# All sums of sums of weights on VectorE, from round 9 on; token buffers of their own in the last layer

### Which function is being tuned?

```python
def _conn_dense(kernel_bool, x):
    return x @ jnp.where(kernel_bool, 1.0, -1.0)
h = jnp.concatenate([x, -x], axis=-1)
h = jax.nn.relu(s0 * _conn_dense(k0, h)) * 2      # 1024 (as 2048) -> 4096
h = jax.nn.relu(s1 * _conn_dense(k1, h)) * 2      # 4096 -> 4096
h = s2 * _conn_dense(k2, h)                       # 4096 -> 1024
...
xn = _layernorm(x)
out = x + attention(xn) + ffn(xn)
```

### Which lines change?

All four sums of a unit are made by VectorE, s3 straight after s1; GpSimd only loads and stores. The units begin after the second product of round 9 instead of round 10, with five units in rounds 10 and 11 and four in each later one; the last one-level sums are made earlier, some of them in rounds 5 and 6. Group 3 has eight token buffers of its own (xa6 to xa13), loaded during its two-level layer. For the other groups, the tokens of two tiles are loaded into another buffer than the one that collects, and are added with the attention; the first half's products start those two buffers rather than add to them. The wait before the one-level layer is split by product, and a copy that marked the end of an attention sum is gone.

```diff
 def xa_of(t, a, i):
-    return (i, (4, 5, 6, 7)[i] if t == NT - 1 else (4, 5, 0, 1)[i])[a]
+    return 6 + 4 * a + i if t == NT - 1 else (i, (4, 5, 0, 1)[i])[a]
+def apart(t, a, i):
+    return t < NT - 1 and a == 1 and i >= 2
+def xl_of(t, a, i):
+    return i if apart(t, a, i) else xa_of(t, a, i)
...
-_places = ((7, 3), (8, 0), (8, 1), (8, 3), (9, 0), (9, 1), (9, 3))
+_places = ((5, 3), (6, 3), (7, 3), (8, 0), (8, 1), (8, 3), (9, 0))
...
-for _r in range(10, 16):
-    for _i, _n in ((0, 3), (1, 1), (3, 2)):
+for _r in range(9, 16):
+    for _i, _n in ((0, 0 if _r == 9 else 3 if _r < 12 else 2), (1, 1), (3, 1)):
...
@@ TensorE, rounds
-            elif kind == "single" and x == 0:
-                te.wait_ge(s_r0, 16)
...
+                if kind == "single" and x == 0:
+                    if prod_ == "P1":
+                        te.wait_ge(s_r11, 16)
+                    elif prod_ == "P2":
+                        te.wait_ge(s_c21a, corners(r)[0])
+                    elif prod_ == "P6":
+                        te.wait_ge(s_r0, 16)
...
@@ VectorE, second(u)
             own(v.tensor_tensor(s1, a21, a22, op=OP.add, saturate=False))
+            own(v.tensor_tensor(s3, a11, a21, op=OP.subtract, saturate=False))
...
@@ add_attention
-            v.wait_ge(s_bx[x], 16 * (loads_before(t, a, x) + 1))
+            y = xl_of(t, a, i)
+            v.wait_ge(s_bx[y], 16 * (loads_before(t, a, y) + 1))
+            if apart(t, a, i):
+                own(v.tensor_tensor(o[:], o[:], xa[y][:], op=OP.add))
...
@@ round_last
+                if apart(t, a, 2 * c[1]) and h == 0:
+                    return nv
                 own(v.tensor_tensor(o, o, snap[si][q][:], op=OP.add))
...
-                v.scalar_tensor_tensor(o, banks[bk][q], cs, o, op0=OP.mult, op1=OP.add).then_inc(done, 1)
+                more = snap[{"P5": 2, "P3": 1}[prod_]][q][:] if apart(t, a, 2 * c[1]) and h == 0 else o
+                v.scalar_tensor_tensor(o, banks[bk][q], cs, more, op0=OP.mult, op1=OP.add).then_inc(done, 1)
...
@@ GpSimd, second(u)
-            g.tensor_tensor(d_b[b][:, 0:2048], din[b][:, 0:2048], din[b][:, 4096:6144],
-                            op=OP.subtract, saturate=False).then_inc(s_s3, 1)
...
@@ GpSimd, before_last
+            if t == NT - 1:
+                load_operands(t, 1)
             blocks_stored(blocks_before(t + 1))
             if t < NT - 1:
                 load_operands(t, 0)
-            else:
-                load_operands(t, 1)
-            for job in range(4):
-                load_xa(t, job)
+                for job in range(4):
+                    load_xa(t, job)
...
@@ GpSimd, rounds
-                    if (r, i) == (9, 3):
+                    if (r, i) == (9, 0):
                         units_stored(g, len(UNITS))
                         g.wait_ge(s_ifft, 4 * NST)
                         load_second(0)
...
                     load_operands(t, 0)
+                    for job in range(8):
+                        load_xa(t, job)
...
                     before_last(t)
-                    for job in range(4, 8):
-                        load_xa(t, job)
                     load_operands(t, 2)
```

More of the change, by code:

```diff
@@ L338, in build_nc @@
     s_pr = [sem(f"s_pr{i}") for i in range(2)]
-    s_bx = [sem(f"s_bx{i}") for i in range(8)]
-    s_ow = [sem(f"s_ow{i}") for i in range(8)]
+    s_bx = [sem(f"s_bx{i}") for i in range(14)]
+    s_ow = [sem(f"s_ow{i}") for i in range(14)]
     s_st = [sem(f"s_st{i}") for i in range(3)]
@@ L389, in build_nc @@
     s_r0 = sem("s_r0")
+    s_r11 = sem("s_r11")
     s_blk = sem("s_blk")
@@ L395, in build_nc @@
     s_s4 = sem("s_s4")
-    s_s3 = sem("s_s3")
     s_scales = sb("s_scales", [128, 16], F32)
@@ L500, in build_nc @@
                 (0, "op1", [128, 5 * 2048], F16, 20), (20, "xa4", [128, D], F32, 4),
-                *[(24 + 4 * i, f"xa{6 + i}", [128, D], F32, 4) for i in range(2)],
+                *[(24 + 4 * i, f"xa{12 + i}", [128, D], F32, 4) for i in range(2)],
+                *[(64 + 4 * i, f"xa{8 + i}", [128, D], F32, 4) for i in range(2)],
                 (88, "part0", [128, D], BF16, 2),
@@ L505, in build_nc @@
                 *[(108 + 4 * i, f"xa{2 + i}", [128, D], F32, 4) for i in range(2)],
+                *[(120 + 4 * i, f"xa{x}", [128, D], F32, 4) for i, x in enumerate((6, 7, 10, 11))],
                 (184, "op0", [128, 5 * 2048], F16, 20), (204, "part1", [128, D], BF16, 2))
@@ L538, in build_nc @@
     OP_AT = {"P1": 0, "P7": 0, "P5": 1, "P2": 2, "P4": 2, "P3": 3, "P6": 4}
-    xa, part_b = [lg[f"xa{i}"] for i in range(8)], [lg["part0"], lg["part1"]]
+    xa, part_b = [lg[f"xa{i}"] for i in range(14)], [lg["part0"], lg["part1"]]
     din, d_a, d_b = ([lh[f"{n}{i}"] for i in range(2)] for n in ("din", "da", "db"))
@@ L599, in outs_before, with outs_until @@
         return sum(xa_of(u, a, i) == x for u in range(t) for a in range(2) for i in range(4))
+    def outs_until(t, a, x):
+        return outs_before(t, x) + sum(xa_of(t, b, i) == x for b in range(a) for i in range(4))
     def loads_before(t, a, x):
-        return outs_before(t, x) + sum(xa_of(t, b, i) == x for b in range(a) for i in range(4))
+        return sum(xl_of(u, b, i) == x for u in range(t + 1) for b in range(2 if u < t else a) for i in range(4))
     def ops_before(t, n, b):
@@ L987, in _ @@
                 te.wait_ge(s_wr[c % RING], 16 * (c // RING + 1))
-                if kind == "double" and prod_ in jit:
+                if kind == "single" and x == 0:
[5 more added lines that the diff above has]
+                        te.wait_ge(s_r0, 16)
+                elif kind == "double" and prod_ in jit:
                     te.wait_ge(s_jit, nj + {"P5": 1, "P6": 2, "P7": 3, "P4": 4}[prod_])
@@ L1521, in second @@
             a11, a12, a21, a22 = (din[b][:, i * 2048:(i + 1) * 2048] for i in range(4))
-            s1, s2, s4 = d_a[b][:, 0:2048], d_a[b][:, 2048:4096], d_b[b][:, 2048:4096]
+            s1, s2 = d_a[b][:, 0:2048], d_a[b][:, 2048:4096]
+            s3, s4 = d_b[b][:, 0:2048], d_b[b][:, 2048:4096]
             v.wait_ge(s_dl[b], 16 * (u // 2 + 1))
@@ L1612, in add_attention @@
                                        op0=OP.mult, op1=OP.add))
-            own(v.scalar_tensor_tensor(o[:, 512:1024], pt[:, 512:1024], ninv[:, at:at + 1], o[:, 512:1024],
-                                       op0=OP.mult, op1=OP.add))
             v.wait_ge(s_dve, nv)
[L1616 to L1621, removed]
+            v.scalar_tensor_tensor(o[:, 512:1024], pt[:, 512:1024], ninv[:, at:at + 1], o[:, 512:1024],
+                                   op0=OP.mult, op1=OP.add).then_inc(s_pad, 1)
         def round_first(r, t, pair):
@@ L1644, in round_first @@
                     v.wait_ge(done, 2 * r + q + 1)
-                    own(v.tensor_scalar(dst[q], dst[q], 0.0, None, op0=OP.max))
+                    op = v.tensor_scalar(dst[q], dst[q], 0.0, None, op0=OP.max)
+                    if i == 0:
+                        op.then_inc(s_r11, 1)
+                    else:
+                        own(op)
                 spot(r, i)
+            v.wait_ge(s_r11, 16 * t + 2 * pair + 2)
             v.wait_ge(s_dve, nv)
@@ L1792, in round_last @@
             cs = s_scales[:, 15:16]
-            a, _ = STEPS[t][n]
+            a, h = STEPS[t][n]
             jobs = (2 * n, 2 * n + 1)
@@ L1798, in piece @@
                 x = xa_of(t, a, 2 * c[1] + q)
-                v.wait_ge(s_bx[x], 16 * (loads_before(t, a, x) + 1))
+                if not apart(t, a, 2 * c[1]):
+                    v.wait_ge(s_bx[x], 16 * (loads_before(t, a, x) + 1))
+                elif h == 0:
+                    v.wait_ge(s_ow[x], 16 * outs_until(t, a, x))
                 return xa[x][:, c[0] * 512:(c[0] + 1) * 512]
@@ L1824, in round_last @@
             v.wait_ge(s_c11, 2 * r + 2)
+            v.wait_ge(s_c22, 2 * r)
+            v.wait_ge(s_c12, 2 * r)
+            v.wait_ge(s_c21v, corners(r)[1])
             for job in jobs:
                 add_attention(t, job)
+            v.wait_ge(s_pad, 8 * t + 2 * n + 2)
             late = [collect((0, 1), 1, q) for q in range(2)]
@@ L1950, in load_second @@
                 g.wait_ge(s_s4, u - 1)
-                g.wait_ge(s_s3, u - 1)
             src = w1c.ap().rearrange("(f m) r p c -> m r p f c", f=2)[2 * grp + q, PROD_AT[p]]
@@ L1958, in second @@
             b = u % 2
-            g.wait_ge(s_dl[b], 16 * (u // 2 + 1))
-            if u >= 2:
-                g.wait_ge(s_db[b], 16 * (u // 2))
-            g.tensor_tensor(d_b[b][:, 0:2048], din[b][:, 0:2048], din[b][:, 4096:6144],
-                            op=OP.subtract, saturate=False).then_inc(s_s3, 1)
             dst = w1d.ap()[grp, PROD_AT[p]].rearrange("j p c -> p j c")[:, :, q * 2048:(q + 1) * 2048]
@@ L1967, in second @@
             g.wait_ge(s_s4, u + 1)
-            g.wait_ge(s_s3, u + 1)
             g.dma_start(dst[:, 2:4], d_b[b][:].rearrange("p (j c) -> p j c", j=2)).then_inc(s_db[b], 16)
@@ L2012, in load_xa @@
```

(14 more changed lines are left out.)

### Where does the old version spend its time?

How to read it: one execution, slowest core, us unless ns; L and a number is a source line. 1 busy time by engine, 2 the same in 40 slices (tenths; PEclk the granted TensorE clock), 3 DMA queues, 4 the chain that set the end, 5 groups by cost and what they waited for, 6 DMA issues and landing times.

```text
span 3051.9 us, 51590 instructions; the slowest of 8 cores (3022.2 to 3051.9 us)
## 1 busy us (share of the span) xinstructions
PE 2813.1 (92%) x17544; PEld 1706.4 (56%) x17544; DVE 2112.4 (69%) x3099; ACT 982.6 (32%) x1300; POOL 505.8 (17%) x580
## 2 busy tenths in 40 slices
PE   5999999998997777998999999899999998999978
PEld 2433444443443333443888864378888445888843
DVE  6478998875269996577566677756666685565656
ACT  6457999863310000331111124111111421111111
POOL 7211222210146553000000010000000000000010
PEclk9778999999998888999999999999999999999988
DMA  9566999933568885456655563865655466565675
GB/s 288 177 211 203 246 276 259 257 107 109 171 203 257 250 260 184 140 192 215 205 173 175 169 204 93 280 197 170 185 165 180 136 232 218 165 187 168 203 246 193
DMA packets 210015, 606.35 MB, mean 199 GB/s; under 512 B 53856, under 2 KB 55904, under 8 KB 204128
## 3 DMA queue, kind: packets, MB, share of 16 engines
q1 hardware_dynamic: 142784, 333.54, 36.6%
q0 software_dynamic: 63808, 257.98, 25.0%
q10 hardware_dynamic: 3168, 11.54, 1.3%
HBM read 445.69 MB, written 148.90 MB: 195 GB/s over the span
## 4 chain that ended last, share of the span: by engine, by line
PE 72%; DVE 13%; DMA 8%; issue 4%; ACT 2%; SPq 0%; DVEq 0%; ACTq 0%; POOL 0%; POOLq 0%
PE pd L961 31%; PE pd L939 12%; PE pd L840 9%; PE pd L971 9%; PE pd L947 7%; DVE da L1529 4%; PE pd L895 2%; DVE da L1527 2%; DMA out<-xa 2%; DMA xring<-x_extra 1%; DMA part<-partial_dram 1%; PE pd L871 1%; DMA ring<-w1c 1%; DMA xa<-x_own 1%; PE pd L756 1%
## 5 line engine op out<-in xcount | busy, mean ns | idle before, releaser
L1191 ACT ACTIVATE snap<-pd,s_scales 128x512 f32<-128x512 f32 x588 | 403.1, 687 | 1802.8 <-PE pd L961 843.3
L961 PE MATMUL pd<-jitP,ring 128*128 128x256 f16 x5376 | 595.9, 273 | 6.7 <-DMA ring<-w1c 6.7
L961 PEld LDWEIGHTS pd<-jitP,ring 128*128 128x128 fp8e4 x5376 | 526.6, 98 | 69.1 <-issue 7.4
L947 PE MATMUL pd<-r0P,ring 128*128 128x512 f16 x1792 | 399.8, 387 | 86.5 <-DVE stage L1669 81.4
L961 PE MATMUL pd<-r0P,ring 128*128 128x256 f16 x4032 | 448.5, 273 | 9.1 <-DVE v L1743 9.1
L971 PE MATMUL pd<-ring,op 128*128 128x512 fp8e4 x1792 | 406.7, 390 | 52.6 <-DVE xa L1812 31.4
L961 PEld LDWEIGHTS pd<-r0P,ring 128*128 128x128 fp8e4 x4032 | 394.1, 98 | 56.8 <-issue 10.6
L947 PEld LDWEIGHTS pd<-r0P,ring 128*128 128x128 fp8e4 x1792 | 177.7, 99 | 308.6 <-issue 105.5
L971 PEld LDWEIGHTS pd<-ring,op 128*128 128x128 f16 x1792 | 178.3, 100 | 280.0 <-issue 92.6
L939 PE MATMUL pd<-xr,ring 128*128 128x512 f16 x1024 | 232.6, 379 | 4.1 <-DVE stage L1739 4.1
L1990 POOL DMA_DIRECT2D r1d<-stage x96 | 51.9, 541 | 990.5 <-DVE stage L1516 883.7
(11 more groups left out here) (191 smaller groups left out, 3171.5 us busy)
## 6 DMA issues: line engine op xcount, KB each, us to landing
ring<-w1c SPq DMA_DIRECT2D x182, 512.0 KB, 4.4
ring<-w1d SPq DMA_DIRECT2D x168, 512.0 KB, 4.2
ring<-w2c SPq DMA_DIRECT2D x112, 512.0 KB, 5.1
r1d<-stage POOLq DMA_DIRECT2D x128, 256.0 KB, 4.8
op<-r1d POOLq DMA_DIRECT2D x16, 2048.0 KB, 11.1
raw<-kraw POOLq DMA_DIRECT2D x56, 512.0 KB, 7.8
din<-w1c POOLq DMA_DIRECT2D x28, 1024.0 KB, 8.8
xring<-x_extra SPq DMA_DIRECT2D x32, 512.0 KB, 8.0
```

The lines of the kernel that those rows point to most:

```text
L947: mm = te.matmul(bank, w[:, at:at + 128], r0[prod][kt // 8][:, kt % 8 * 512:(kt % 8 + 1) * 512], start=(prod in OPENS and kt == 0), stop=( ...
L961: mm = te.matmul(bank[:, mi * 256:(mi + 1) * 256], w[:, at:at + 128], rhs, start=(prod in OPENS and kt == 0 and mi == 0), stop=(prod in (" ...
L1191: sc.activation(snap[i][q][:], banks[0][q], AF.Copy, scale=scale).then_inc(s_snap, 1)
```

### What were the times without the change?

| what | us |
| --- | --- |
| time, median of 3 runs (lowest to highest) | 3057.13 (3044.59 to 3080.04) |
| the profiled execution: its time, its span | 3053.49, 3051.9 |
| busy: PE, DVE, ACT, POOL | 2813.1, 2112.4, 982.6, 505.8 |
| one-level layer on PE (L947): first start, last start | 756.0, 1236.8 |
| its first 512 matmuls, back to back | 113.41 |
| L1527, L1529, L1531, mean of 28 each (DVE, 128x2048 fp8) | 2.285, 5.786, 2.292 |
| L1962, mean of 28 (POOL, the same size) | 4.208 |
| one eviction L1669, one rectify L1516 (DVE) | 0.747, 0.427 |
| loads of din (1 MB), of op (2 MB): median from issue to landing | 8.8, 11.1 |
| longest load of part (256 KB) in the last 180 us | 19.1 |

### What happened to the run time?

The edit saved 4.1% of the run time.

The kernel after takes 2940.3 us (median of 4 runs, 2928.13 to 2943.45); the kernel before took 3062.74 us beside it (median of 4). The ratio is 0.9594, with a 95% interval of 0.9529 to 0.9659: 4.1% faster, about 122 us. In some executions of these kernels the cores of one die show a lower granted clock and take longer; every time and ratio here leaves those out.

What follows compares the result with a forecast made beforehand. TensorE was taken to bound the kernel, except where VectorE holds it up. From 3057 us, 60 for the one-level stage, 5 for the finer wait and 25 for tokens gave 2967 us, range 2930 to 3010.

Steps and rivals of the forecast that it cites:

- That VectorE bounds the layer: One-level layer: VectorE, busy 301 of 310 us from 870 to 1180 us, holds TensorE up; one eviction wait is 81.4 us.
- That GpSimd's subtraction holds VectorE's operation up: Sums of a unit: L1529 takes 5.73 us because it appears to wait for GpSimd's subtraction, ending 2.2 us after it.
- What the cheaper unit is worth: One-level layer: without GpSimd, four operations take about 9.4 us instead of 10.5 us a unit, 28 units 263 instead of 294.
- The gain of the layer: One-level layer: cheaper units begun in round 9 just fit the time left, and the stage gains about 60 us.
- 20 to 25 us of waiting: One-level layer: waiting left by three units in a row in rounds 10 and 11 and din loads landing in 8.8 us.
- the layer's matmuls at 397 us: One-level layer: 1792 unhindered matmuls need 397 us, from 512 in 113.41 us; the stage runs 481 us.
- The tokens: Last layer: early or separate buffers take perhaps 25 of 44 us of waits, 31.4 for xa and 13.0 for an operand.
- That loads of part still hold VectorE up: Last layer: loads of part still queue behind 2 MB operands even with the new token buffers.
- The finer waits: Before the one-level layer: the finer wait gains about 5 us.
- The strongest way to slower: One-level layer: L1529 keeps 5.73 us, a unit becomes 12.6 us, din loads add 2 or 3; time about 3090 us.

### Why was the prediction right in direction and too small in size?

The main cause of the 122 us is VectorE's load in the one-level layer. The sums of sums of weights are made there in 28 units. Six of them stood in a round that TensorE could finish in 48 us, and TensorE waited 81.4 us for evictions queued behind them. Begun one round earlier and spread to at most five a round, with GpSimd's subtraction given to VectorE, they leave 10.8 us of that wait. These two steps together, without the rest of the change, made the kernel 2.2% faster (ratio 0.9777, 0.9727 to 0.9826).

Point by point:

- **That VectorE bounds the layer: right.** With a useless subtraction on GpSimd added to the kernel after, one operation of VectorE in each of the 28 units took 3.7 us longer, and the kernel lost 75.6 us in this layer and the one behind it, all of its gain there.
- **That GpSimd's subtraction holds VectorE's operation up: right.** With the subtraction moved to VectorE and the places unchanged, the operation fell from 5.7 to 2.29 us. With a subtraction added again to the kernel after, the second operation of each unit rose from 2.28 to 5.94 us. So four operations cost 9.15 us where three had cost 10.36. The Trainium skill, "SBUF — State Buffer", section "Who interferes with whom", says that a VectorE instruction with two SBUF inputs contends with a GpSimd instruction that reads SBUF, and that the ports they share are an exclusive lock; these traces agree, with the 3.7 us added to a 2.28 us operation.
- **What the cheaper unit is worth: it depends on the places.** The prediction gave one gain of 60 us for the cheaper unit and the new places together. In the old places, the subtraction moved to VectorE shortened the layer and the one behind it by 24 us; in the new places by 14 us more (521.4 to 507.3 us). The new places alone, with GpSimd still subtracting, brought 58.5 us. The larger part is the new places; their earlier start and their spreading were not run apart.
- **The gain of the layer: predicted 60 us, measured 76.** The term that was mis-sized is "20 to 25 us of waiting" that should be left, for units in a row in rounds 10 and 11 and for loads of din slower than a unit. Where the waiting is was right: with the change, the two waits lie in these two rounds, 4.3 and 3.0 us on core 3. On that core the layer fell from 481 to 396 us with these 7.3 us of waits left, and 8 us were given back in the next first layer, where VectorE still had the last unit to finish (99.2 to 107.1 us, 5.5 of them one wait for ScalarE's copy behind it). Loads that land in 9.6 us against units of 9.2 held VectorE up for only 2.9 us on that core and 9.4 us on the slowest.
- **The clock was left out.** The prediction priced the layer's matmuls at 397 us, the pace of a stretch with a granted clock of 0.98, and counted only waits. In the layer before, with TensorE halting, the clock was 0.91 (0.83 from 1020 to 1120 us, core 3) and the matmuls were busy for 400.1 us; after, at 0.99, for 389.6 us (medians of all cores). In the four last layers together they went from 399.3 to 391.2 us. So about 7 and 8 us came with the removed waits and were in no term of the sum. Core 3, the slowest before, gained more: 8.7 us in the last layer of group 3 alone (108.4 us at 0.85, 99.7 us at 0.94), where the other cores went from 100.2 to 105.9 us to 98.8 to 102.4 us.
- **The tokens: predicted 25 us, measured 37 to 39.** With the token buffers alone the kernel took 3017.3 us, ratio 0.9873 (0.9810 to 0.9937), and the part from the first last layer on was 37 us shorter. The term that was mis-sized is the share, 25 of 44 us: of the 31.4 and 13.0 us of waits for xa and for an operand, 8.5 us are left for xa on the slowest core and none for the operand, and the faster clock comes on top. Against it stands a cost that the prediction did not have: group 3's two-level layer, during which its tokens are loaded, went from 345.6 to 350.2 us. That loads of part still hold VectorE up was right: it waits 13.2 us for them in the last layer of group 3 on core 3, after 9.2 before.
- **The finer waits: predicted about 5 us.** The first layer of group 0 took 116.1 us before and 111.9 us after. With the new places but the old wait it took 117.1 us, so the finer waits bring about 5 us and earlier sums cost about 1. This was read from traces; the waits were not run alone.

The strongest way to slower was that VectorE's second sum of a unit would keep its 5.7 us without GpSimd, with the loads of din adding more. It failed at its first condition: the sum takes 2.29 us.

Read on cores 4, 6 and 7, the three parts of the run are 4.2, 76.0 and 30.8 us shorter, 111 together; as medians of all eight cores 4.2, 75.9 and 36.6, 117 together. What comes ahead of them took 637 us in both kernels. The two profiled executions differ by 116 us; the rest of the 122 us lies in the spread between executions (3044.59 to 3080.04 us before).

### What carries over to other kernels?

Where an engine does side work for another that runs in rounds, compare what it has to do in each round with the length of that round, not the totals alone. With the cheaper units in the old places, VectorE had 28 x 9.15 = 256 us of sums and an estimated 34 us of evictions (six eighths of the layer's 45) for six rounds of 48.3 us, 290 us: in total that just fits. TensorE still waited 58.6 us, nearly all of it in the four rounds that had six units. An operation that takes two or three times as long as its twin on the same shapes is worth a look at who else was running: here a helper engine meant to share the work cost VectorE more (3.4 us) than the work itself (2.3 us). And a wait that is taken away on TensorE gives back more than its own length where the clock had fallen during it.

### What did the runs show of the hardware that was not expected?

A VectorE operation held up by GpSimd shows no idle time in front of it: the hold is counted in its own duration (5.73 us for 2.29 us of work). So VectorE looked busy for 301 of 310 us in the middle of the one-level layer before, while about 3.4 us of each unit were waiting. In the kernel before on core 3, the held operation ends 2.15 us after GpSimd's subtraction in every one of the 28 units (2.146 to 2.159 us). GpSimd's own start seems to be held too: a subtraction issued while an operation of VectorE ran ends 3.69 us after the end of that operation, in the median of the 28, while its reported time varies from 3.83 to 5.13 us; that it starts only then is not shown.

What halting cost beyond its own length follows the waits through all traces. The 1792 matmuls of the one-level layer (medians of all cores) were busy for 400.1 us before, at a granted clock of 0.91 with about 81 us of waits for evictions; for 398.8 us at 0.93 with the subtraction moved to VectorE alone (57 us of waits); for 394.1 us at 0.98 with the new places alone (15 us); and for 389.6 us at 0.99 with the whole change (9 us). With a useless subtraction put back on GpSimd it was 400.5 us at 0.93 again (65 us).
